# A message-passing kernel on one core: edge ranks and places computed beside pass 0, source counts beside pass 2, source walk lists in a phase after pass 2

## What was changed

The function that counted and sorted in front is replaced by one that counts destinations only. Its one-hot matrices are laid out with the tiles innermost and all operands are bfloat16; the old ones compared float32 operands. A class holds this count, and pass 2 runs it a second time for the sources, one group of 16 tiles every eight steps of its first 25 iterations; pass 2 has two banks of sums where it had four. The ranks are computed in pass 0: VectorE does one of four operations of a node tile after the one-hot of a step in the first four batches; in between comes a sum over partitions, and in the last four batches two operations of a node tile add its offset. The float32 product and sum that put a rank into place become one predicated copy, and the comparison writes bfloat16. The walk lists of the sources are made in a phase of their own between pass 2 and node phase 3; the old lists by source were stored to memory and loaded in pass 3.

```diff
+COUNT_TILES = 16
+COUNT_GROUPS = -(-EDGE_TILES // COUNT_TILES)
+COUNT_COLS = COUNT_GROUPS * COUNT_TILES
...
-def node_counts_and_sort(nc, k):
+class NodeCounts:
+    def __init__(self, nc, k, sb, ps, sem, name):
+        self.nc, self.k = nc, k
+        T = COUNT_TILES
...
+        self.low, self.high = sb(name + "low", [P, COUNT_COLS], BF16), sb(name + "high", [P, COUNT_COLS], BF16)
+        self.numbers = sb(name + "numbers", [P, P, T], BF16)
+        self.oh_low, self.oh_high = sb(name + "oh_low", [P, 2, P, T], BF16), sb(name + "oh_high", [P, 2, NODE_TILES, T], BF16)
...
+    def dve_begin(self, link, which):
+        nc, k = self.nc, self.k
+        nc.vector.memset(self.zeros[:, :], 0.0).then_inc(self.zeroed, 1)
+        link(nc.vector.tensor_scalar(self.low_i[:, :], k.ids[:, which, :], 127, None, ALU.bitwise_and))
+        link(nc.vector.tensor_scalar(self.high_i[:, :], k.ids[:, which, :], 7, None, ALU.arith_shift_right))
+        nc.vector.tensor_copy(self.numbers[:, :, :], k.iota[:, :].unsqueeze(2).to_broadcast([P, P, COUNT_TILES]))
+        nc.vector.tensor_copy(self.low[:, :], self.low_i[:, :])
+        link(nc.vector.tensor_copy(self.high[:, :], self.high_i[:, :]))
+        link(nc.vector.memset(self.high[:, EDGE_TILES:], -1.0))
+    def dve_group(self, dve, g, b):
+        nc, T = self.nc, COUNT_TILES
+        dve.wait_ge(self.counted, g + 1)
+        nc.vector.tensor_tensor(self.oh_low[:, b, :, :], self.numbers[:, :, :],
+                                self.low[:, bass.ds(g * T, T)].unsqueeze(1).to_broadcast([P, P, T]), ALU.is_equal)
+        nc.vector.tensor_tensor(self.oh_high[:, b, :, :], self.numbers[:, 0:NODE_TILES, :],
+                                self.high[:, bass.ds(g * T, T)].unsqueeze(1).to_broadcast([P, NODE_TILES, T]), ALU.is_equal
+                                ).then_inc(self.oh_ready, 1)
+    def pe_begin(self, pe):
+        pe.wait_ge(self.zeroed, 1)
+        self.nc.tensor.matmul(self.sum_ps[0:NODE_TILES, :], self.zeros[:, 0:NODE_TILES], self.zeros[:, :],
+                              start=True, stop=True).then_inc(self.counted, 2)
+    def pe_tiles(self, pe, g, b, first, last):
+        if first == 0:
+            pe.wait_ge(self.oh_ready, g + 1)
+        for t in range(first, last):
+            ins = self.nc.tensor.matmul(self.sum_ps[0:NODE_TILES, :], self.oh_high[:, b, :, t], self.oh_low[:, b, :, t],
+                                        start=False, stop=True, skip_group_check=True)
+        if last == COUNT_TILES:
+            ins.then_inc(self.counted, 1)
+    def pe_end(self, pe):
+        pe.wait_ge(self.copied, 1)
+        self.nc.tensor.transpose(self.sum_ps[:, 0:NODE_TILES], self.counts[:, :], self.k.ident[0:NODE_TILES, 0:NODE_TILES]
+                                 ).then_inc(self.turned, 1)
+    def dve_end(self, dve, link, which):
+        nc, k = self.nc, self.k
+        dve.wait_ge(self.counted, COUNT_GROUPS + 2)
+        nc.vector.tensor_copy(self.counts[:, :], self.sum_ps[0:NODE_TILES, :]).then_inc(self.copied, 1)
+        dve.wait_ge(self.copied, 1)
+        if which == 0:
+            link(nc.vector.tensor_reduce(k.tile_counts[0:NODE_TILES, 0:1], self.counts[:, :], AX.X, ALU.add))
+        dve.wait_ge(self.turned, 1)
+        link(nc.vector.tensor_copy(k.cnt[:, which, :], self.sum_ps[:, 0:NODE_TILES]))
+def destination_counts(nc, k):
...
                 link = Chain(dve, chain_s)
+                link(nc.vector.memset(k.tile_counts[:, :], 0.0))
                 dve.wait_ge(loaded, 32)
...
+                counts.dve_begin(link, 0)
+                with dve.Fori(0, COUNT_GROUPS // 2) as i:
+                    for b in range(2):
+                        counts.dve_group(dve, i * 2 + b, b)
+                counts.dve_group(dve, COUNT_GROUPS - 1, 0)
+                counts.dve_end(dve, link, 0)
             @block.tensor
             def _(pe):
+                counts.pe_begin(pe)
+                with pe.Fori(0, COUNT_GROUPS // 2) as i:
+                    for b in range(2):
+                        counts.pe_tiles(pe, i * 2 + b, b, 0, COUNT_TILES)
+                counts.pe_tiles(pe, COUNT_GROUPS - 1, 0, 0, COUNT_TILES)
+                counts.pe_end(pe)
-def walk_lists(nc, k):
+def walk_lists(nc, k, name, by_source=False):
...
-        B, W = ROW_BLOCKS, 3
+        B, W = ROW_BLOCKS, 2
...
-            @block.sync
-            def _(sp):
-                sp.wait_ge(walk_ready, 1)
-                sp.dma_start(k.walk_list, list2[:, :]).then_inc(walk_out, 16)
-                sp.dma_start(k.walk_releases, releases2[:, :]).then_inc(walk_out, 16)
-                sp.dma_start(k.walk_n128, n128_2[:, :]).then_inc(walk_out, 16)
-                sp.wait_ge(walk_out, 48)
...
+                pool.wait_ge(iota_s, 5)
+                if by_source:
+                    return
...
-                for w, steps in ((1, PAIR_STEPS), (2, PAIR_STEPS), (0, STEPS)):
+                for w, steps in ((1, PAIR_STEPS), (0, STEPS))[:1 if by_source else 2]:
...
+                if by_source:
+                    return
...
 def pass_0(nc, k):
...
+        PER = -(-NODE_TILES // (BESIDE // 2))
+        tile_i = sb("p0_tile_i", [P, EDGE_TILES], I32)
+        tile_of, same, none = (sb("p0_" + n, [P, EDGE_TILES], BF16) for n in ("tile_of", "same", "none"))
+        scan, rank = sb("p0_scan", [P, EDGE_TILES]), sb("p0_rank", [P, EDGE_TILES])
+        tot, end, off = (sb("p0_" + n, [P, 64]) for n in ("tot", "end", "off"))
+        before_ps, all_ps, column_ps = rot.lx_ps[:, 0, 0:NODE_TILES], rot.lx_ps[:, 1, 0:NODE_TILES], rot.lx_ps[0:NODE_TILES, 2, 0:1]
+        rank_s, tot_ready, off_made = sem("p0_rank_chain"), sem("p0_tot_ready"), sem("p0_off_made")
...
+                linked = Chain(dve, rank_s)
+                linked(nc.vector.tensor_scalar(tile_i[:, :], k.ids[:, 1, 0:EDGE_TILES], 7, None, ALU.arith_shift_right))
+                nc.vector.memset(k.place[:, EDGE_TILES:], OUT_OF_BOUNDS)
+                nc.vector.memset(none[:, :], 0.0)
+                nc.vector.memset(rank[:, :], 0.0)
+                linked(nc.vector.tensor_copy(tile_of[:, :], tile_i[:, :]))
+                rank_base = linked.n
...
+                def rank_part(i, u):
+                    if u >= 4 * PER:
+                        return
+                    linked.loop(i, 4 * PER, rank_base + u)
+                    h, part = i * PER + u // 4, u % 4
+                    if part == 0:
+                        linked(nc.vector.tensor_scalar(same[:, :], tile_of[:, :], col(k.iota, h), None, ALU.is_equal))
+                    elif part == 1:
+                        linked(nc.vector.tensor_tensor_scan(scan[:, :], same[:, :], none[:, :], 0.0, ALU.add, ALU.add))
+                    elif part == 2:
+                        linked(nc.vector.copy_predicated(rank[:, :], same[:, :].bitcast(mybir.dt.int16), scan[:, :]))
+                    else:
+                        linked(nc.vector.tensor_copy(col(tot, h), scan[:, EDGE_TILES - 1:EDGE_TILES]))
+                def offset_part(i, u):
+                    if u >= 2 * PER:
+                        return
+                    linked.loop(i - BESIDE // 2, 2 * PER, offset_base + u)
+                    h = (i - BESIDE // 2) * PER + u // 2
+                    if u % 2 == 0:
+                        linked(nc.vector.tensor_scalar(same[:, :], tile_of[:, :], col(k.iota, h), None, ALU.is_equal))
+                    else:
+                        linked(nc.vector.scalar_tensor_tensor(rank[:, :], same[:, :], col(off, h), rank[:, :], ALU.mult, ALU.add))
+                def halfway():
+                    nonlocal offset_base
+                    linked.n = rank_base + 4 * PER * (BESIDE // 2)
+                    nc.vector.tensor_scalar(end[:, 0:1], tot[:, 0:1], 0.0, None, ALU.mult).then_inc(tot_ready, 1)
+                    dve.wait_ge(tot_ready, 1)
+                    linked(nc.vector.memset(off[:, :], 0.0))
+                    dve.wait_ge(off_made, 1)
+                    nc.vector.tensor_copy(k.tile_counts[0:NODE_TILES, 1:2], column_ps)
+                    linked(nc.vector.tensor_tensor_scan(end[:, 0:NODE_TILES], all_ps, none[:, 0:NODE_TILES], 0.0, ALU.add, ALU.add))
+                    linked(nc.vector.tensor_tensor(off[:, 0:NODE_TILES], end[:, 0:NODE_TILES], all_ps, ALU.subtract))
+                    linked(nc.vector.tensor_tensor(off[:, 0:NODE_TILES], off[:, 0:NODE_TILES], before_ps, ALU.add))
+                    linked(nc.vector.tensor_scalar(off[:, 0:NODE_TILES], off[:, 0:NODE_TILES], -1.0, None, ALU.add))
+                    offset_base = linked.n
+                offset_base = None
+                def step(i, u, late):
                     if u == 0:
                         fresh()
                     _, tile = at(i * U, u)
                     one_hot(i, u + PAIR_LEAD)
+                    (offset_part if late else rank_part)(i, u)
                     walk.add(dve, k.acc, i * U, u, tile)
```

(180 more changed lines are left out.)

66 lines of the change are left out of this document (10 added, 56 removed).

## The computation

```python
src = src[_o]; dst = dst[_o]                      # sorted by dst
h = jnp.maximum(_layernorm(x, axis=-1), 0.0)
# layer 0: deg from dst; out = segment_sum(h[src] * norm, dst)
x = x + _L0_gnn_ref(h, L0_gnn_W, edge_index)
# layer 1: q[dst] . k[src], v[src], edge_attr_64; segment_sum over dst
x = x + _L1_gnn_ref(h, edge_index, edge_weight, edge_attr_64, ...)
# layer 2: messages both ways; sums over dst and over src, divided by counts of both
msg_dst = jnp.concatenate([tails, heads], axis=0)
agg = jax.ops.segment_sum(messages, msg_dst, num_segments=n)
counts = jax.ops.segment_sum(jnp.ones_like(msg_dst, dtype=H.dtype), msg_dst, num_segments=n)
agg = agg / counts[:, None]
# layer 3: a product of 100000 plane rotations (src, dst, edge_weight), then x @ m
x = x + _L3_gnn_ref(h, edge_weight, src, dst)
```

## The kernel as it stood

| what | us |
|---|---|
| median of 3 runs | 7647.1 (7645.15 to 7649.09) |
| profiled execution | 7641.49, span 7639.8 |
| busy over the span | TensorE 5305.0 (69%), VectorE 4704.5 (62%), GpSimd 4199.7 (55%), ScalarE 1483.8 (19%) |

### One profiled run, no edit

The page is one execution under the profiler, slowest core; times in us unless marked ns, Lnnn a source line. Parts: engine busy times, 40 slices in busy tenths (PEclk is TensorE's granted clock), DMA queues, the critical chain, the costliest instruction groups (busy, mean ns, idle before and its releaser), DMA issues. The chain is left out here.

```text
span 7639.8 us, 132878 instructions
## 1 busy us (share of the span) xinstructions
PE 5305.0 (69%) x18728; PEld 3148.1 (41%) x18729; DVE 4704.5 (62%) x11140; ACT 1483.8 (19%) x4734; POOL 4199.7 (55%) x4498
## 2 busy tenths in 40 slices
PE   3500077676644799999999945778776888888644
PEld 3500055555433455555555532222235444444433
DVE  8987755555544677777777734444444666565455
ACT  0000000000011466666666610000002000000111
POOL 0000577777555577777777657777764666666100
PEclk9999588888877799999999968999998999999876
DMA  0000433333366566666666686666653666566111
GB/s 34 0 0 2 119 96 97 96 96 97 108 192 197 172 194 194 194 193 194 192 192 195 185 244 172 193 194 192 194 167 92 180 170 181 167 169 169 48 58 62
DMA packets 703799, 1086.57 MB, mean 142 GB/s; under 512 B 105809, under 2 KB 538517, under 8 KB 703462
## 3 DMA queue, kind: packets, MB, share of 16 engines
q0 software_dynamic: 224144, 644.50, 29.3%
q1 hardware_dynamic: 479446, 440.05, 20.2%
HBM read 924.81 MB, written 159.98 MB: 142 GB/s over the span
## 5 line engine op out<-in xcount | busy, mean ns | idle before, releaser
L725 PE MATMUL p_acc<-p_rows,p_s 128*128 x5376 | 2232.1, 557 | 457.1 <-SPq L691 243.8
L725 PEld LDWEIGHTS p_acc<-p_rows,p_s 128*128 128x128 f32 x5376 | 1022.1, 202 | 1565.7 <-issue 1500.1
L715 DVE TENSOR_TENSOR sums<-sums,p_acc 128x512 f32 (+1 forms) x1344 | 801.3, 596 | 696.3 <-PE p_acc L725 674.4
L1494 POOL DMA_INDIRECT p_rows<-tab_h,p_rows x782 | 758.1, 969 | 481.1 <-DMA p_rows<-tab_sorted 275.1
L1151 POOL DMA_INDIRECT sums<-tab_kv,p_idx x832 | 832.3, 1000 | 334.6 <-issue 210.9
L1286 PE MATMUL p_d<-p_wd,p_ea 65*128 65x512 f32 x1664 | 957.7, 659 | 0.0
L2081 POOL DMA_INDIRECT p_rows<-tab_h,p_idx x782 | 776.2, 993 | 298.1 <-issue 279.3
L880 POOL DMA_INDIRECT p_rows<-tab_y,p_idx x782 | 753.7, 964 | 305.8 <-issue 242.8
L1185 DVE TENSOR_TENSOR p_qk<-p_sq,sums 128x256 f32<-128x256 f32 x832 | 352.4, 424 | 358.8 <-PE p_sq L1291 184.6
L632 POOL DMA_INDIRECT tab_sorted<-sums,p_pidx x416 | 436.4, 1049 | 203.4 <-issue 97.5
L632 POOL DMA_INDIRECT tab_sorted<-sums,n_pidx x371 | 388.3, 1047 | 286.2 <-DMA sums<-in_e_rows 156.0
(11 more groups left out here) (402 smaller groups left out, 7396.1 us busy)
## 6 DMA issues: line engine op xcount, KB each, us to landing
sums<-in_e_rows SPq DMA_DIRECT2D x787, 129.0 KB
p_rows<-tab_sorted SPq DMA_DIRECT2D x391, 258.0 KB
p_rows<-in_e_rows SPq DMA_DIRECT2D x391, 256.0 KB
p_ea<-in_ea_t SPq DMA_DIRECT2D x832, 32.5 KB
sums<-tab_kv,p_idx POOLq DMA_INDIRECT x832
tab_kv<-sums SPq DMA_DIRECT2D x7, 1792.0 KB, 8.9
n_x<-tab_x SPq DMA_DIRECT2D x14, 896.0 KB, 6.4
p_rows<-tab_y,p_idx POOLq DMA_INDIRECT x782
```

What stands on the lines that cost most here:

```text
L715: self.nc.vector.tensor_tensor(sums, sums, self.acc_ps[s % self.banks][:, 0:self.width], ALU.add).then_inc(self.added, 1)
L725: last = self.nc.tensor.matmul(self.acc_ps[s % self.banks][:, 0:self.width], self.s_mat[:, s % self.slots, j, :], flat[:, bass.ds(slot * ( ...
L1494: pool.indirect_dma_start(out=walk.rows[:, u, j, 0:D], out_offset=None, in_=k.tab_h, in_offset=bass.IndirectOffsetOnAxis(ap=walk.rows[:, u ...
```

## Forecast, written ahead of the run

VectorE was taken to bound the front and GpSimd, issuing gathers, to pace pass 0. 7647 - 565 + 120 + 35 + 30 = 7267 us; predicted 7260 us, range 7150 to 7390.

## Measured

Run time went down by 2.8%.

The changed kernel takes 7432.45 us (median of 4 runs, 7424.32 to 7432.88), the kernel before 7646.12 us beside it: ratio 0.972, interval 0.9703 to 0.9737. It is 214 us faster, where the forecast of 7260 us made it 387.

A forecast was written before the change was run, and what follows sets the result against it.

The forecast's parts named there:

- In front 565 us were to be saved: Before pass 0: gross gain of 565 us from removing the sort, cheaper counting and dropping the second list.
- In front, VectorE bounds the kernel: Before pass 0: no other engine has work beside VectorE that matters, so VectorE work removed there is time saved.
- The sort: Before pass 0: its whole-width operations with their gaps take 355 us, all removed from the front.
- the old counts: Before pass 0: both counts together took about 320 us, one count of 49 groups 154 us at the old rate.
- the shorter walk lists: Before pass 0: dropping the second list there saves 10 us.
- The new count takes 120 us, with TensorE's products at the old rate: Destination count in front: TensorE's products set 91 us if bfloat16 comparisons go faster; taken as 120 us, saving 200 us.
- Pass 0 grows by 120 us: Pass 0: about 200 us of the added VectorE work fits in holes at best, so it grows by 120 us.
- New work: Pass 0, VectorE: 180 us in the first half, 78 us in the second, some 60 us of chained waits.
- Pass 2 grows by 35 us: Pass 2: 120 us more on each of VectorE and TensorE mostly fits beside GpSimd's pace; growth 35 us.
- The source-list phase costs 30 us: New phase between pass 2 and node phase 3: a chain of small operations between barriers, about 30 us.

## Review

### Why the prediction was wrong

The prediction was 7260 us with a range of 7150 to 7390 us; the changed kernel took 7432.45 us, faster than before by 214 us. The direction held, the size did not. **The gain is 486 us saved in front of pass 0 less 204 us that pass 0 grew, 40 us of pass 2 and 33 us around and in pass 3: 209 us in the profiled executions, 214 us by the medians.** Two terms carry the miss: the destination count was sized at 120 us and took 186, and pass 0 was to grow by 120 us and grew by 204. In front 565 us were to be saved.

**In front, VectorE bounds the kernel: right before the change.** The two old counts and the sort filled these stretches of the kernel before (start and end, length, then busy us and instructions of TensorE, its weight loads, VectorE, ScalarE and GpSimd, granted clock, DMA share, GB/s):

```profile
68.00:374.00 306.00, 182.73 (x1566) 162.20 (x1566) 303.50 (x190) 0.00 (x0) 0.00 (x0) 1.00 0.00 0
374.00:734.00 360.00, 1.09 (x4) 0.93 (x4) 305.07 (x352) 0.00 (x0) 0.00 (x0) 1.00 0.00 0
```

The sort was put at 355 us and took 360; the old counts were put at 320 us and took 306; the shorter walk lists saved 8 us where 10 were taken.

**The new count takes 120 us, with TensorE's products at the old rate: that step failed.** The prediction let TensorE set the pace if the bfloat16 comparisons went faster, at 182.3 us for 1564 products, or 117 ns each. TensorE did set it, at another rate. The new layout puts 16 tiles innermost, so that each product streams 128 columns that lie 32 bytes apart, and a product took 234 ns. The count took 186 us with TensorE busy for 183 of them at granted clock 1.00, and VectorE waited 95.9 us for it. With the columns side by side, and the weights still strided, a product took 122 ns and the count stretch 136 us in place of 186. The page "SBUF — State Buffer" of the Trainium skill (section "Door 1: The DMA port swizzle") says that reads want at least two hits in a 16-byte line and that a read which crosses to a new line each time pays; the doubled product agrees with that.

**The layout bought its fast comparison with that read.** With tiles innermost, 2048 bfloat16 comparisons took 1.225 us; with the value broadcast along the inner axis they took 2.295 us. "VectorE: DVE Perf Modes" of the Trainium skill (section "What auto-detection actually checks") says that two-source operations take the faster mode where every operand is 16-bit and steps by one; both numbers agree. So each layout makes one engine fast and the other slow: 16 products at 234 ns are 3.74 us a group against 1.79 us of comparisons, 16 at 122 ns are 1.95 us against 2.87.

**Pass 0 grows by 120 us: right that VectorE has holes, wrong in both sizes.** New work was put at 318 us, with 200 us hidden. VectorE's wait for products, read as 164 us over the pass, was 166.1 us: 164 was all idle time before 432 of the 448 additions. Pass 0 before and after the change, columns as above, and VectorE's wait for products before an addition (total us, times, longest):

```profile
943.00:2032.00 1089.00, 755.71 (x3338) 581.13 (x3339) 619.62 (x1442) 33.42 (x69) 762.82 (x828) 0.87 0.33 95
DVE sums L715 <- PE p_acc L725: 166.1, 126, 3.1
```
```profile
456.00:1748.00 1292.00, 835.03 (x3342) 639.51 (x3342) 858.72 (x1767) 33.56 (x69) 836.32 (x830) 0.82 0.28 80
DVE sums L677 <- PE p_acc L687: 32.8, 34, 3.2
```

Over pass 0 VectorE's busy time went from 619.6 to 858.7 us, 239 more (258 were predicted); its issue and its hand-offs from one of its own operations to the next, by its list of waits, from about 246 to 367 us, 121 more (60 were predicted); its waits for other engines from about 229 to 73 us, 156 hidden. 239 + 121 - 156 = 204 us. So 44 us less were hidden than reckoned, and the hand-offs cost 61 us more. An addition behind a rank operation waits for that operation's end, 287 times for about 0.25 us each, 71.5 us in all; the other 50 us are more issue. With the same operations in a phase of their own in front, pass 0 took 1063 us: they are its whole growth.

**The holes were not where the work was put.** In the first half of pass 0 52 of 56 steps of a batch carry an operation, and nothing was left to fill: with each scan done twice the half grew by 97.5 us for 92.6 us of scans. In the second half the 26 operations of a batch stood in its first 26 steps, which took 3.33 us each (2.53 before), while the other 30 took 2.15 us (2.21 before). With the same operations on every second step the late half fell from 602.1 to 573.5 us and the kernel to 7399.58 us. TensorE's granted clock in pass 0 fell too, from 0.87 to 0.82, and some gathers there became longer; neither sets the pace of the first half, since added VectorE work came out in full. Of the 76 us by which the late half had grown, 47 stayed with the operations spread.

**Pass 2 grows by 35 us: the size held, by luck, as the reason did not.** It grew by 40 us. The prediction let 120 us of new work on each of VectorE and TensorE fit mostly beside GpSimd's pace. In fact TensorE was 98% busy against 80%, since 784 products at the 234 ns of the count are 183 us, and the gathers beside the count's comparisons got 22 us longer in all. By its busy share TensorE took the pace over, but that is not shown alone: with the columns side by side TensorE was relieved, the comparisons got longer, and pass 2 took 1150 us in place of 1122.

**The source-list phase costs 30 us; it cost 15** between the last gather of pass 2 and the first of pass 3, with the loads of the stored lists gone. The growth of pass 3 by 16 us was not foreseen, and its cause stays open; with the ranks in front it was gone.

**What the move of the ranks is worth.** With the ranks computed in front by the same cheaper operations the kernel took 7506.88 us, and pass 0 1063 us. Moving them beside pass 0 therefore gains 74 us: 303 us in front become 209 us of longer pass 0 and 17 us of longer pass 3, with small differences elsewhere. The other 139 us of the gain come from the rest. That kernel's front is 183 us shorter than before the change: half the counting (306 to 186 us), the shorter lists (8 us) and, by what is left, some 55 us of cheaper rank operations. Pass 2 and the new phase took 39 and 15 us of it back.

### What to carry to other kernels

Price work that moves beside a loop as busy time plus its hand-offs, and count as hidden only the waits for other engines in the very steps that get it; spread it over the steps that wait. When a layout is changed for one engine, price the reads of the engine that consumes it: here a comparison halved and the product that reads it doubled, and the slower of the two set the pace. Where three engines stand near the pace of a loop, relieving one need not help: with cheap products and dear comparisons pass 2 got longer.

### What the runs showed of the hardware

- A bfloat16 product with 128 streamed columns took 234 ns where the columns lay 32 bytes apart and 122 ns where they lay side by side, the weights being strided in both; with both side by side, in the kernel before, it took 117 ns.
- A scan over 782 elements took 1782 ns from bfloat16 input and 1788 ns from float32: the type did not matter. The comparison of 782 elements to one value fell from 628 to 432 ns with bfloat16.
- GpSimd's indirect gathers became longer beside VectorE's comparisons of two tensors, and only those that started while one ran. In pass 2, 45 such gathers took 1456 ns on the mean where the two comparisons of a group took 1.2 and 0.56 us, and 48 took 2411 ns where they took 2.3 and 0.56 us. The 34 and 35 gathers that already ran when a comparison started took 975 and 963 ns, near the 960 ns of the kernel before. "SBUF — State Buffer" of the Trainium skill (section "Who interferes with whom") says that a VectorE instruction with two SBUF inputs contends with a GpSimd instruction that reads SBUF; the lengths agree, as a gather reads its indices there.
